# Two attention layers with two feed-forwards on one core: tokens turned by a transposing DMA, query products in three fp16 terms, GpSimd's normalisation in four stages

## The chip, the cores and the metric

The kernel runs on one core of a Trainium2 chip, as one launch. The metric is the device time of the launch in microseconds (us), the median of several runs. The engines are named as the profile names them: PE is TensorE (PEld its weight loads), DVE is VectorE, ACT is ScalarE, POOL is GpSimd, and SP is SyncE, which here only issues DMAs.

## The reference, cut to what matters

Eight batches of 512 tokens, each 256 wide, go through two layers. Every layer adds a cross-attention (16 heads of 16, keys and values from a context of 512 tokens) and then a feed-forward of 1024 hidden units to the residual. Both read a layer norm of the residual.

```
x = x + xattn0(layernorm(x), ctx, mask)     # softmax(q k^T / 4) v, then w_O
x = x + ffn0(layernorm(x))                  # router keeps 4 of 16 blocks of 64, relu
x = x + xattn1(layernorm(x), ctx)
x = x + ffn1(layernorm(x))                  # exact gelu
...
def _layernorm(x, axis=-1, eps=1e-05):
    m = jnp.mean(x, axis=axis, keepdims=True)
    v = jnp.var(x, axis=axis, keepdims=True)
    return (x - m) / jnp.sqrt(v + eps)
```

Each product that reads `layernorm(x)` needs it with the 256 features on the partitions, while the norm itself is taken with the tokens on the partitions. So every normalised batch is turned (transposed) once for the attention and once for the feed-forward.

## The kernel before, in words

**Runs, groups, steps and slots.** A run `r` is one batch in one layer: 0 to 7 are the batches in the first layer, 8 to 15 in the second. A run's 16 heads are four groups `g`, 64 groups in all. The order of all engines is written out by hand: a step `t` handles one group at each stage of a software pipeline, and has eight slots `s`. Group `g` has its query scores in step `g`, its key scores and exponentials in step `g + 3`. Every engine is programmed with the same loop over `t` and `s` and works through its own instructions strictly in order; semaphores alone hold it back. Step `t` can be found in the trace by PE's one small matmul of the row maxima (`max_rows`, L598), in slot 1 of the step: the 38th of them is step 38.

**What a run does and when.** For run `r` the attention's statistics are in step `4r - 4` (`STATS`), its turn in step `4r - 3` (`TURN`, slots 0 and 4), its query and key products in steps `4r - 2` and `4r - 1` (`PROJ`; `project`, query in slot 0, key in slot 4), its value product in `4r` and `4r + 1`, its output product in `4r + 8` and `4r + 9`. In the first layer the feed-forward runs beside the attention of later runs: statistics in step `4r + 9` (`F_STATS`), turn in step `4r + 10` (`F_TURN`, slots 3 and 5), router logits in slot 1 of `4r + 11`, first products (`first_product`, eight a run) from `4r + 12` on, each followed by its second product (`second_product`) three slots or more later. The second layer's feed-forwards come after the attention, in a tail from step 66 on (`TAIL`), one run a step. There they have PE almost to themselves: each slot has one first product and twelve matmuls of a second product.

**Turning the tokens.** POOL's `normalise` (L1178 to L1191) writes the normalised tokens `xn` in fp32. PE transposes them against an identity in halves of four 128x128 blocks (`turn`, L606) into a PSUM bank. ACT copies a half out: `turned_x` (L802) to `xnT` for the attention, `turned_xf` (L808) to `xraw` for the feed-forward, scaled by 2048. For the feed-forward POOL then splits each half in an fp16 high and low part (`token_halves`, L1227 and L1229) in `xnTf`. The feed-forward's products (L677, L651) are three fp16 terms over two halves of the 256 features, six matmuls of 512 columns; the weights are split the same way, scaled by powers of two that DVE works out (`part_maxima`, `whole_maxima`, `all_scales`). The query product (L619, `xnT` by `wq`) is fp32 and has two matmuls, which the profile lists as four records.

**Banks and queues.** PSUM has a ring of seven banks (five while feed-forward sums occupy two) for scores, products and turns alike; a table written at build time (`turn_tables`) says which bank each use takes and whose use must be drained before. SP issues nearly all DMAs: rows of the split queries and keys out to DRAM and back as heads (`rows_out` L427, `rows_in` L442), the softmax sums (`sums_in` L455, `recs_out` L459, `normal_in` L465), and contexts. It, too, works in order and stops at a wait.

Of the kernel before, what the change touches and what calls it, by code (L numbers as in the profile page):

```python
# [34 lines left out]
def merged(nc, ins, out, B, S, D, FF):  # L35
# [115 lines left out]

    def scales_at(t):

        return W_AT.index(t - 5) if t - 5 in W_AT else None
# [8 lines left out]
    def slot_turns(t, s):  # L163
# [11 lines left out]
        r = at_step(t, TURN)  # L175
        if r is not None and s in (0, 4):
            yield ("x", r, s // 4), "act", 0
        if project_at(t, s) is not None:
            yield ("p", *project_at(t, s)), "act", 1
        r = ffn_at(t, F_TURN, -1)  # L180
        if r is not None and s in (3, 5):
            yield ("y", r, s // 4), "act", 0
# [64 lines left out]
    XTURN = [KF["x" if kind == "a" else "y", r, 1] for _, (kind, r) in XSEQ]  # L247

    with ExitStack() as ctx:
# [26 lines left out]
        xnT = sb("xnT", [P, KT, S], F32)  # L276
# [26 lines left out]
        xraw = sb("xraw", [P, KT, 2 * P], F32)  # L303
# [4 lines left out]
        xnTf = sb("xnTf", [P, 2, 2, KT, S], F16)  # L308
        hT = sb("hT", [P, 3, 2, S], F16)
        piece_max = sb("piece_max", [P, 2, 4], F32)  # L310
        part_max = sb("part_max", [P, 2, 4], F32)
        whole_max = sb("whole_max", [4, 1], F32)
        largest = sb("largest", [P, 2, 4], F32)
        power = sb("power", [P, 2, 4], F32)
        inverse = sb("inverse", [P, 2, 4], F32)
        up = sb("up", [P, 2, 4], F32)
        down = sb("down", [P, 2, 4], F32)
# [14 lines left out]
        onesf = probs[:, 2, 1, 0:P]  # L332

# [18 lines left out]
        whi, wlo, xfhi, xflo = sem("whi"), sem("wlo"), sem("xfhi"), sem("xflo")  # L352
        hhi, hlo = sem("hhi"), sem("hlo")
        piece, part, scaled, upd = sem("piece"), sem("part"), sem("scaled"), sem("upd")
        SCALED = (9, 16)
# [18 lines left out]
        def _(sp):  # L374
# [11 lines left out]
            def load_wq(l):  # L386
                if l > 0:
                    sp.wait_ge(kfilled, KF["p", B - 1, 1, 0] + 1)
                sp.dma_start(wq[:, :, :], ins["wq"][l].rearrange("(k p) c -> p k c", p=P)).then_inc(wq_in, 16)
# [95 lines left out]
            for t in range(T_FIRST + 1, T_LAST + 1):  # L485
                r = at_step(t, LOAD)
                if r is not None and 0 < r < B:
                    load_x(r)

# [22 lines left out]
                if g is not None and g % 2 == 1:  # L512
                    sums_in(g // 2)
                if t in W_AT:
                    load_w(W_AT.index(t))
                r = at_step(t, PROJ - 1)
                if r is not None and r > 0:
                    load_c(r)
                if t == TB * B + PROJ - 2:
                    load_wq(1)  # L520
# [16 lines left out]
        def _(pe):  # L537
# [62 lines left out]
            def turn(key, kind, r, half_):  # L600

                pe.wait_ge(xnd, TB * XI[kind, r] + 2 * half_ + 2)
                bank = bank_of((key, r, half_))
# [6 lines left out]
            def project(r, m, kind):  # L610
                if m == 0 and kind == 0:
                    pe.wait_ge(wq_in, 16 * (layer_of(r) + 1))
                    pe.wait_ge(kdrained, KD["x", r, 1] + 1)
# [3 lines left out]
                bank = bank_of(("p", r, m, kind))  # L617
                for k in range(KT):
# [27 lines left out]
            def logits(r):  # L646
                pe.wait_ge(wlo, 1)
                pe.wait_ge(xflo, 2 * (r + 1))
                bank = bank_of(("l", r))
                for m, (a, b, k) in enumerate((a, b, k) for a, b in ((0, 0), (0, 1), (1, 0)) for k in range(KT)):  # L650
                    last = pe.matmul(bank[0:NB, :], rw[:, a, k, :], xnTf[:, r % 2, b, k, :], start=(m == 0), stop=(m == 5))  # L651
# [16 lines left out]
            def first_product(r, c):  # L668
                if c == 0:
                    pe.wait_ge(xflo, 2 * (r + 1))  # L670
# [5 lines left out]
                for m, (a, b, k) in enumerate((a, b, k) for a, b in ((0, 0), (0, 1), (1, 0)) for k in range(KT)):  # L676
                    last = pe.matmul(bank, w1[:, a, k, c * P:(c + 1) * P], xnTf[:, r % 2, b, k, :],  # L677
# [23 lines left out]
            def largest_turned(l):  # L701
                pe.wait_ge(part, 3 * (l + 1))
                bank = bank_of(("w", l))
                pe.transpose(bank[0:4, 0:P], part_max[:, l, :], ident_sb[:, :]).then_inc(qfilled, 1)

            def largest_spread(l):
                emptied(("w", l))
                bank = bank_of(("u", l))
                pe.matmul(bank[:, 0:4], whole_max[:, :].to_broadcast([4, P]), ident_sb[0:4, 0:4],
                          start=True, stop=True).then_inc(qfilled, 1)  # L710

            def step(t, masked):
                for s in range(8):
# [13 lines left out]
                    r = at_step(t, TURN)  # L727
                    if r is not None and s in (0, 4):
                        turn("x", "a", r, s // 4)
                    if project_at(t, s) is not None:  # L730
                        project(*project_at(t, s))
                    r = ffn_at(t, F_TURN, -1)
                    if r is not None and s in (3, 5):
                        turn("y", "f", r, s // 4)
# [50 lines left out]
        def _(act):  # L785
# [12 lines left out]
            def turned_x(r, half_):  # L798
                act.wait_ge(kfilled, KF["x", r, half_] + 1)
                if r > 0:  # L800
                    act.wait_ge(kfilled, KF["p", r - 1, 1, 0] + 1)
                act.copy(xnT[:, :, 2 * half_ * P:(2 * half_ + 2) * P].rearrange("p k (t c) -> p t k c", t=2),  # L802
                         ps[:, BANK["x", r, half_], :].rearrange("p (t k c) -> p t k c", t=2, k=KT)).then_inc(kdrained, 1)

            def turned_xf(r, half_):
                act.wait_ge(kfilled, KF["y", r, half_] + 1)
                need(act, xflo, 2 * r + half_, 2 * r + half_)
                act.activation(xraw[:, :, :].rearrange("p k (t c) -> p t k c", t=2),  # L808
                               ps[:, BANK["y", r, half_], :].rearrange("p (t k c) -> p t k c", t=2, k=KT), ACT.Copy,
                               scale=X_SCALE).then_inc(kdrained, 1)  # L810

            def projected(r, m, kind):
# [3 lines left out]
                act.activation(q32[:, :], ps[:, BANK["p", r, m, kind], :], ACT.Identity,  # L816
# [509 lines left out]
```

## Time and profile before

| what | value |
|---|---|
| time, median of 3 runs (lowest to highest) | 1337.32 us (1337.2 to 1337.42) |
| the profiled execution's own time | 1337.85 us |
| its span in the profile | 1336.0 us |
| mean granted clock of TensorE | 0.991 of full speed |
| PE busy | 1239.1 us, 93% |
| DVE busy | 852.5 us, 64% |
| ACT busy | 806.5 us, 60% |
| POOL busy | 610.2 us, 46% |

The shares are means over the start (to about 45 us), the first layer (to about 870 us), the second layer's attention (to about 1150 us) and the tail. An engine's busy time counts its instructions, not its waits. PE's matmuls overlap, so what a group of matmuls takes of PE is read from its start to the start of the next group, not from its busy time.

### The profile page before, as it was taken

What the parts mean: (1) busy time and instruction counts of PE and PEld (TensorE: products, weight loads), DVE (VectorE), ACT (ScalarE), POOL (GpSimd) and SP (SyncE); (2) the same over time, 40 slices, a digit from 0 to 9 for tenths busy, and PEclk for the clock granted to TensorE, in tenths of its full rate; (3) what the DMA queues carried; (4) which work ended last, traced back from release to release, by engine and by line L of the source; (5) the groups of instructions that cost most, each with busy time, mean ns of one, the idle gap of its engine ahead of it and who ended that gap; (6) DMA issues with size and microseconds to landing.
All of it is one profiled execution on the core that took longest, in us unless ns stands there. A gap on an engine that the chain in (4) does not pass through costs nothing. (4 is left out here: it accounts for less than half of the span.)

```text
span 1336.0 us, 22415 instructions
## 1 busy us (share of the span) xinstructions
PE 1239.1 (93%) x7620; PEld 501.6 (38%) x7676; DVE 852.5 (64%) x1643; ACT 806.5 (60%) x1491; POOL 610.2 (46%) x741
## 2 busy tenths in 40 slices
PE   4799999999999999999999999989999998999998
PEld 1222324333343333433334333332232332467665
DVE  3898876576565655656656565678787788344343
ACT  1277675555555556555555655667677678865664
POOL 7335863644536455354443543336452210554450
PEclk9799999999999999999999999999999999999999
DMA  6543444332323314233141332424344351110000
GB/s 172 142 111 102 118 131 123 87 82 70 100 48 84 85 59 102 61 84 81 60 104 39 84 77 61 116 66 116 90 122 113 90 116 57 42 33 33 17 33 32
DMA packets 103284, 111.63 MB, mean 84 GB/s; under 512 B 19456, under 2 KB 81664, under 8 KB 103168
## 3 DMA queue, kind: packets, MB, share of 16 engines
q1 hardware_dynamic: 90272, 92.32, 27.3%
q10 hardware_dynamic: 12896, 17.84, 4.1%
q8 instruction: 64, 1.05, 0.3%
q14 instruction: 52, 0.43, 0.1%
HBM read 63.21 MB, written 46.66 MB: 82 GB/s over the span
## 5 line engine op out<-in xcount | busy, mean ns | idle before, releaser
L926 DVE TENSOR_REDUCE nmax<-ps 128x1 bf16<-128x512 f32 x1024 | 652.7, 686 | 348.1 <-PE ps L562 346.1
L790 ACT ACTIVATE probs<-ps 128x512 f32<-128x512 f32 x1024 | 551.5, 596 | 407.2 <-PE ps L577 406.6
L591 PE MATMUL ps_o<-probs,v_sb 128*32 128x512 f32 x2048 | 273.3, 604 | 9.8 <-ACT oraw L822 6.0
L562 PE MATMUL ps<-stack 48*128 48x512 f16 x1024 | 217.2, 384 | 13.9 <-DMA stack<-img 8.4
L695 PE MATMUL ps<-w,hT 128*128 128x256 f16 x1536 | 209.1, 274 | 8.2 <-DVE x_sb L979 4.8
L577 PE MATMUL ps<-stack 49*128 49x512 f16 x1024 | 203.7, 386 | 13.4 <-ACT probs L790 4.4
L677 PE MATMUL ps<-xnTf,w 128*128 128x512 f16 x768 | 187.1, 380 | 4.4 <-ACT probs L790 3.4
L577 PEld LDWEIGHTS ps<-stack 49*128 49x128 f16 x1024 | 49.8, 93 | 328.4 <-issue 154.8
L695 PEld LDWEIGHTS ps<-w,hT 128*128 128x128 f16 x1536 | 136.2, 98 | 94.3 <-issue 58.4
L1236 POOL CAST hT<-h 128x512 f16<-128x512 f32 x64 | 39.0, 610 | 181.4 <-ACT h L845 181.4
L971 DVE SCALAR_TENSOR_TENSOR hT<-h,up,hT 128x512 f16<-128x512 f32 x64 | 53.7, 839 | 105.6 <-ACT hT L853 105.5
L1212 POOL CAST qhl<-q 128x512 f16<-128x512 f32 x64 | 39.2, 612 | 149.9 <-ACT q L816 146.5
L677 PEld LDWEIGHTS ps<-xnTf,w 128*128 128x128 f16 x768 | 69.8, 98 | 89.1 <-issue 17.9
L848 ACT ACTIVATE h<-ps,b,down 128x512 f32<-128x512 f32 x64 | 49.7, 777 | 64.2 <-PE ps L677 64.2
L1178 POOL TENSOR_SCALAR rstd<-mv 128x4 f32<-128x4 f32 x32 | 7.7, 241 | 170.4 <-DVE mv L961 170.1
L1221 POOL TENSOR_TENSOR oT<-num,rbc 128x512 f32<-128x512 f32 x32 | 40.6, 1269 | 95.4 <-DMA num<-oscr 90.1
L562 PEld LDWEIGHTS ps<-stack 48*128 48x128 f16 x1024 | 57.5, 95 | 54.5 <-DVE nmax L926 15.5
L1214 POOL TENSOR_TENSOR qhl<-q,qhl 128x512 f16<-128x512 f32 x64 | 74.1, 1158 | 5.2
L1238 POOL TENSOR_TENSOR hT<-h,hT 128x512 f16<-128x512 f32 x64 | 74.0, 1156 | 5.2
L1191 POOL TENSOR_SCALAR xn<-x_sb,rstd 128x256 f32<-128x256 f32 x128 | 73.5, 586 | 5.5 <-issue 5.2
L619 PE MATMUL ps<-cT,wk 128*128 128x512 f32 x128 | 65.1, 632 | 9.3 <-DMA cT<-in_ctx 9.3
L630 PE MATMUL ps<-wv,cT 128*128 128x256 f32 x256 | 66.5, 404 | 3.9 <-DVE nmax L926 3.9
(107 smaller groups left out, 1131.9 us busy)
## 6 DMA issues: line engine op xcount, KB each, us to landing
img<-qhl SPq DMA_DIRECT2D x192, 128.0 KB
stack<-img SPq DMA_DIRECT2D x62, 384.0 KB, 5.9
oscr<-oraw ACTq DMA_DIRECT2D x64, 256.0 KB, 4.0
rbc<-rscr SPq DMA_DIRECT2D x32, 256.0 KB
num<-oscr SPq DMA_DIRECT2D x32, 256.0 KB
cT<-in_ctx SPq DMA_DIRECT2D x15, 512.0 KB, 3.7
x_sb<-in_x SPq DMA_DIRECT2D x8, 512.0 KB, 4.7
out<-x_sb SPq DMA_DIRECT2D x8, 512.0 KB, 2.9
```

Source lines behind the costliest of these rows:

```text
L562: last = pe.matmul(out_ap, stack[rows, q, qt * P:(qt + 1) * P], stack[rows, k, :], start=True, stop=not masked)
L577: last = pe.matmul(out_ap, stack[rows, k, kt * P:(kt + 1) * P], stack[rows, q, :], start=True, stop=not masked)
L591: last = pe.matmul(ps_o[32 * j:32 * (j + 1), :], v_sb[:, r % 2, kt * H + (g % TB) * G + j, :], probs[:, n % 3, j, :], start=(kt == 0), sto ...
L619: last = pe.matmul(bank, (wq, wk)[kind][:, k, m * P:(m + 1) * P], xnT[:, k, :] if kind == 0 else cT[:, k, :], start=(k == 0), stop=(k == K ...
L630: last = pe.matmul(bank[:, tt * D:(tt + 1) * D], cT[:, k, at], wv[:, k, :], start=(k == 0), stop=(k == KT - 1))
L677: last = pe.matmul(bank, w1[:, a, k, c * P:(c + 1) * P], xnTf[:, r % 2, b, k, :], start=(m == 0), stop=(r >= B and m == 5))
L695: last = pe.matmul(ps_t[:, y_bank(r) + tt // 2, tt % 2, :], hT[:, n % 3, a, tt * P:(tt + 1) * P], w2[:, b, c, :], start=(c == 0 and m == 0 ...
L790: act.activation(probs[:, e % 3, j, :], ps[:, BANK["e", g, kt, j], :], ACT.Exp, scale=1.0 / DH**0.5).then_inc(kdrained, 1)
L926: dve.tensor_reduce(nmax[:, g % 2, c:c + 1], ps[:, BANK["s", g, qt, pair, a], :], AX_X, ALU.max).then_inc(qdrained, 1)
L1191: pool.tensor_scalar(xn[:, tt, :], x_sb[:, rows_of(r) + tt, :], rstd[:, 2, tt:tt + 1], rstd[:, 1, tt:tt + 1], ALU.add, ALU.mult).then_inc( ...
L1214: pool.tensor_tensor(qhl[:, kind, 1, :], q32[:, :], qhl[:, kind, 0, :], ALU.subtract).then_inc(qlo, 1)
L1238: pool.tensor_tensor(hT[:, n % 3, 1, :], h32[:, n % 2, :], hT[:, n % 3, 0, :], ALU.subtract).then_inc(hlo, 1)
```

## The change

The tokens are turned by a DMA. POOL's `normalise` now makes `xn` scaled by 2048, then an fp16 high part and a low part with the tokens still on the partitions (`xh`, 128 x 2048 fp16), and one DMA on SP's queue with `transpose=True` writes its sixteen 128x128 blocks turned into `xaT` (attention) or `xfT` (feed-forward). PE's `turn`, ACT's two copies and POOL's `token_halves` go, except for the attention of run 0, which is turned by PE as before. The query product of runs 1 to 15 becomes three fp16 terms, six matmuls; its weights are scaled and split by POOL (`query_weights`, once a layer), for which the scales of `wq` are worked out in a third round of DVE's and PE's small scale operations at the start. `normalise` is cut in four stages (statistics to factors, four `xn`, high part, low part) that stand in slots of their own, and the feed-forward's statistics and averages move from slots 4 to 7 and the next step's slot 0 to slots 1 to 6 of the same step.

```diff
+    def stage_at(t, s):
+
+        r = at_step(t, STATS)
+        if r is not None and s in (4, 6, 7):
+            return "a", r, (4, 6, 7).index(s)
+        r = at_step(t, STATS + 1)
+        if r is not None and s == 0:
+            return "a", r, 3
+        r = at_step(t, F_STATS)
+        if r is not None and r < B and s in (6, 7):
+            return "f", r, s - 6
+        r = at_step(t, F_STATS + 1)
+        if r is not None and r < B and s in (0, 2):
+            return "f", r, 2 + s // 2
+        r = ffn_at(t, F_TURN, -1)
+        if r is not None and r >= B and s < 4:
+            return "f", r, s
+        return None
...
+            def turn(kind, r):
+
+                i = XI[kind, r]
+                sp.wait_ge(xhlo, i)
+                if kind == "a" and r > 1:
+                    sp.wait_ge(kfilled, KF["p", r - 1, 1, 0] + 1)
+                if kind == "f" and r > 1:
+                    sp.wait_ge(kfilled, KF["h", r - 2, NC - 1] + 1)
+                dst = xaT[:, :, :, :, :] if kind == "a" else xfT[:, r % 2]
+                sp.dma_start(dst.rearrange("p t h k c -> p (t h k) c"), xh[:, :, :, :].rearrange("p t h d -> p (t h d)"),
+                             transpose=True).then_inc(xtd, 16)
...
+                if kind == 0 and r > 0:
+                    for i, (a, b, k) in enumerate((a, b, k) for a, b in ((0, 0), (0, 1), (1, 0)) for k in range(KT)):
+                        last = pe.matmul(bank.rearrange("p (t c) -> p t c", t=TB), wqh[:, a, k, m * P:(m + 1) * P],
+                                         xaT[:, :, b, k, :], start=(i == 0), stop=(i == 5))
...
             def logits(r):
                 pe.wait_ge(wlo, 1)
-                pe.wait_ge(xflo, 2 * (r + 1))
+                pe.wait_ge(xtd, 16 * XI["f", r])
...
-                    last = pe.matmul(bank, w1[:, a, k, c * P:(c + 1) * P], xnTf[:, r % 2, b, k, :],
+                    last = pe.matmul(bank.rearrange("p (t c) -> p t c", t=TB), w1[:, a, k, c * P:(c + 1) * P], xfT[:, r % 2, :, b, k, :],
...
-                    r = ffn_at(t, F_TURN, -1)
-                    if r is not None and s in (3, 5):
-                        turn("y", "f", r, s // 4)
...
+                if stage == 2 and i > 0:
+                    pool.wait_ge(xnd, TB * (i + 1))
+                    need(pool, xtd, 16 * (i - 1), i - 1)
+                    pool.tensor_copy(xh[:, :, 0, :], xn[:, :, :]).then_inc(xhhi, 1)
+                if stage == 3 and i > 0:
+                    pool.wait_ge(xhhi, i)
+                    pool.tensor_tensor(xh[:, :, 1, :], xn[:, :, :], xh[:, :, 0, :], ALU.subtract).then_inc(xhlo, 1)
```

The lines in the rows below are those of each kernel's own file. On PE, slots 2 to 5 of step 38 (run 7's feed-forward is turned there, `ident_sb` and `xn`; the scores are `ps<-stack`, the first product `xnTf,w`, the second `w,hT`) stood so before:

```order
L677 MATMUL ps<-xnTf,w 128x512 x6
L682 MATMUL ps<-penT,spread 128x512
L577 MATMUL ps<-stack 128x512 x2
L562 MATMUL ps<-stack 128x512 x2
L606 MATMUL ps<-ident_sb,xn 128x128 x4
L591 MATMUL ps_o<-probs,v_sb 32x512 x4
L577 MATMUL ps<-stack 128x512 x2
L562 MATMUL ps<-stack 128x512 x2
L619 MATMUL ps<-cT,wk 128x512 x2
L577 MATMUL ps<-stack 128x512 x2
L562 MATMUL ps<-stack 128x512 x2
L695 MATMUL ps<-w,hT 128x256 x3
```

and the same place now:

```order
L729 MATMUL ps<-xfT,w 128x512 x6
L734 MATMUL ps<-penT,spread 128x512
L619 MATMUL ps<-stack 128x512 x2
L604 MATMUL ps<-stack 128x512 x2
L633 MATMUL ps_o<-probs,v_sb 32x512 x4
L619 MATMUL ps<-stack 128x512 x2
L604 MATMUL ps<-stack 128x512 x2
L671 MATMUL ps<-cT,wk 128x512 x2
L619 MATMUL ps<-stack 128x512 x2
L604 MATMUL ps<-stack 128x512 x2
L747 MATMUL ps<-w,hT 128x256 x6
```

The turn is gone from between scores and `ps_o`, and the second product's six matmuls stand together, where a second turn had parted them.

On SP, the DMAs from step 38 on stood so before (`den` are the softmax sums, `img` the split rows, `stack` the heads):

```order
L427 DMA img<-qhl 8x16x512 x3
L455 DMA den<-oscr 128x1x32
L427 DMA img<-qhl 8x16x512 x3
L459 DMA rscr<-rec 128x32
L442 DMA stack<-img 48x8x512 x2
```

and now:

```order
L459 DMA img<-qhl 8x16x512 x3
L487 DMA den<-oscr 128x1x32
L450 DMA_TRANSPOSE xfT<-xh 128x16x128
L459 DMA img<-qhl 8x16x512 x3
L491 DMA rscr<-rec 128x32
L474 DMA stack<-img 48x8x512 x2
```

The feed-forward's transposing DMA stands behind the sums and ahead of the key's rows. The attention's stands at the head of its step, ahead of the sums' reciprocals.

On POOL, the part of run 7's feed-forward in steps 37 and 38 stood so before, from the end of step 37 (`oT` is the attention's division, `qhl` the split query or key, `hT` the split hidden units):

```order
L1221 TENSOR_TENSOR oT<-num,rbc 128x512
L1178 TENSOR_SCALAR rstd<-mv 128x4
L1180 TENSOR_SCALAR rstd<-mv 128x4
L1182 TENSOR_TENSOR rstd<-rstd,half 128x4
L1191 TENSOR_SCALAR xn<-x_sb,rstd 128x256 x4
L1212 CAST qhl<-q 128x512
L1214 TENSOR_TENSOR qhl<-q,qhl 128x512
L1236 CAST hT<-h 128x512
L1238 TENSOR_TENSOR hT<-h,hT 128x512
L1227 CAST xnTf<-xraw 128x2x256
L1229 TENSOR_TENSOR xnTf<-xraw,xnTf 128x2x256
```

and now:

```order
L1249 TENSOR_SCALAR rstd<-mv 128x4
L1251 TENSOR_SCALAR rstd<-mv 128x4
L1253 TENSOR_TENSOR rstd<-rstd,half 128x4
L1265 TENSOR_SCALAR xn<-x_sb,rstd 128x256 x4
L1302 TENSOR_TENSOR oT<-num,rbc 128x512
L1270 CAST xh<-xn 128x4x256
L1293 CAST qhl<-q 128x512
L1295 TENSOR_TENSOR qhl<-q,qhl 128x512
L1273 TENSOR_TENSOR xh<-xn,xh 128x4x256
L1308 CAST hT<-h 128x512
L1310 TENSOR_TENSOR hT<-h,hT 128x512
```

The factors and `xn` moved ahead of the division, and the two splits of twice the length stand on either side of the split query.

## Rows read from the trace of the kernel before

**Rows 1.** Two stretches of 40 us: PE, PEld, DVE, ACT, POOL busy us; clock; DMA share; GB/s.

```profile
640.00:680.00 40.00, 38.53 (x231) 14.99 (x236) 23.45 (x43) 23.27 (x45) 21.16 (x26) 1.00 0.20 61
960.00:1000.00 40.00, 37.50 (x235) 12.77 (x237) 32.42 (x60) 28.17 (x57) 23.31 (x32) 1.00 0.49 118
```

**Rows 2.** PE in order of time, steps 37 to 39: start us, us, instructions.

```profile
717.22 0.66 PE L606 MATMUL ps<-ident_sb,xn 128*128 128x128 f32 x4
717.76 1.47 PE L677 MATMUL ps<-xnTf,w 128*128 128x512 f16 x6
719.38 0.39 PE L577 MATMUL ps<-stack 49*128 49x512 f16 x2
...
737.51 1.98 PE L619 MATMUL ps<-xnT,wq 128*128 128x512 f32 x4
739.43 0.39 PE L577 MATMUL ps<-stack 49*128 49x512 f16 x2
...
745.49 0.63 PE L606 MATMUL ps<-ident_sb,xn 128*128 128x128 f32 x4 [0.56 <-ACT probs L790]
746.05 1.07 PE L591 MATMUL ps_o<-probs,v_sb 128*32 128x512 f32 x8
...
750.67 0.63 PE L606 MATMUL ps<-ident_sb,xn 128*128 128x128 f32 x4
751.13 0.49 PE L695 MATMUL ps<-w,hT 128*128 128x256 f16 x3
...
760.94 1.46 PE L651 MATMUL ps<-xnTf,rw 128*16 128x512 f16 x6
```

**Rows 3.** PE in order of time in the second layer, steps 53 and 54.

```profile
994.66 0.63 PE L606 MATMUL ps<-ident_sb,xn 128*128 128x128 f32 x4 [0.53 <-DVE x_sb L942]
995.23 0.39 PE L577 MATMUL ps<-stack 49*128 49x512 f16 x2
...
1001.90 1.96 PE L619 MATMUL ps<-xnT,wq 128*128 128x512 f32 x4 [0.53 <-ACT probs L790]
```

**Rows 4.** PE in order of time in the tail.

```profile
1152.74 2.76 PE L677 MATMUL ps<-xnTf,w 128*128 128x512 f16 x12 [1.01 <-POOL xnTf L1229]
...
1180.76 0.60 PE L606 MATMUL ps<-ident_sb,xn 128*128 128x128 f32 x4
1181.20 1.46 PE L677 MATMUL ps<-xnTf,w 128*128 128x512 f16 x6
...
1194.66 1.46 PE L677 MATMUL ps<-xnTf,w 128*128 128x512 f16 x6
```

**Rows 5.** SP's queue, step 38: start us, us of issuing, DMA.

```profile
749.60 0.62 SPq L455 DMA_DIRECT2D den<-oscr  x1
```

**Rows 6.** POOL in order of time: steps 52, 65 and 67.

```profile
983.94 2.16 POOL L1191 TENSOR_SCALAR xn<-x_sb,rstd 128x256 f32<-128x256 f32 x4 [0.18 <-issue]
...
1144.17 2.17 POOL L1191 TENSOR_SCALAR xn<-x_sb,rstd 128x256 f32<-128x256 f32 x4 [0.17 <-issue]
...
1178.77 2.82 POOL L1201 TENSOR_TENSOR x_sb<-x_sb,b_b 128x1024 f32<-128x1024 f32 x1
```

**Rows 7.** POOL's groups: line, form, count, busy us, mean ns, idle before.

```profile
L1229 POOL TENSOR_TENSOR xnTf<-xraw,xnTf 128x512 f16<-128x512 f32 x32 | 37.0, 1155 | 2.6
...
L1227 POOL CAST xnTf<-xraw 128x512 f16<-128x512 f32 x32 | 20.0, 624 | 32.5 <-ACT xraw L808 32.5
...
L1162 POOL TENSOR_SCALAR w1raw<-w1raw,up 128x256 f32<-128x256 f32 x16 | 14.8, 924 | 0.0
```

**Rows 8.** DMA: a queue's packets, MB and share; issues, KB each, median us to landing.

```profile
q1 hardware_dynamic: 90272, 92.32, 27.3%
...
stack<-img SPq DMA_DIRECT2D x62, 384.0 KB, 5.9
...
cT<-in_ctx SPq DMA_DIRECT2D x15, 512.0 KB, 3.7
...
rscr<-rec SPq DMA_DIRECT2D x32, 16.0 KB, 1.4
```

More of the change, by code:

```diff
@@ L488, in _ @@
                     load_x(r)
+                r = at_step(t, TURN)
+                if r is not None and r > 0:
+                    turn("a", r)
+                r = ffn_at(t, F_TURN, -1)
+                if r is not None and r >= B:
+                    turn("f", r)
                 for m in range(2):
@@ L513, in _ @@
                     sums_in(g // 2)
+                r = ffn_at(t, F_TURN, -1)
+                if r is not None and r < B:
+                    turn("f", r)
                 if t in W_AT:
                     load_w(W_AT.index(t))
+                if t == 2:
+                    load_wq(1)
                 r = at_step(t, PROJ - 1)
@@ L519, in _ @@
                 if t == TB * B + PROJ - 2:
-                    load_wq(1)
                     load_wk()
@@ L598, in max_rows, with first_turn @@
                 pe.matmul(bank[0:G * TB, 0:P], nmax[:, g % 2, :], identb[:, :], start=True, stop=True).then_inc(kfilled, 1)
[L600 to L603 removed]
+            def first_turn(half_):
+                pe.wait_ge(xnd, 2 * half_ + 2)
+                bank = bank_of(("x", 0, half_))
                 for tt in range(2):
@@ L701, in largest_turned @@
             def largest_turned(l):
-                pe.wait_ge(part, 3 * (l + 1))
+                pe.wait_ge(part, PARTS[l])
                 bank = bank_of(("w", l))
-                pe.transpose(bank[0:4, 0:P], part_max[:, l, :], ident_sb[:, :]).then_inc(qfilled, 1)
+                pe.transpose(bank[0:5, 0:P], part_max[:, l, :], ident_sb[:, :]).then_inc(qfilled, 1)
             def largest_spread(l):
@@ new lines, in normalise @@
+            def normalise(kind, r, stage):
+                i = XI[kind, r]
+                if stage == 0:
+                    pool.wait_ge(mvd, TB * (i + 1))
+                    pool.tensor_scalar(rstd[:, 0, :], mv[:, :, 1], EPS, X_SCALE**-2, ALU.add, ALU.mult).then_inc(var1, 1)
+                    need(pool, xnd, TB * i, i)
+                    pool.tensor_scalar(rstd[:, 2, :], mv[:, :, 0], -1.0, None, ALU.mult).then_inc(negd, 1)
+                    pool.wait_ge(var1, i + 1)
+                    pool.tensor_tensor(rstd[:, 1, :], rstd[:, 0, :], half[:, :], ALU.pow).then_inc(rsd, 1)
+                if stage == (1 if i > 0 else 0):
+                    pool.wait_ge(negd, i + 1)
+                    pool.wait_ge(rsd, i + 1)
+                    if i == 1:
+                        pool.wait_ge(kfilled, KF["x", 0, 1] + 1)
+                    if i > 0:
+                        need(pool, xhlo, i - 1, i - 1)
+                        before_kind, before_r = XSEQ[i - 1][1]
+                        if before_kind == "f" and before_r < B:
+                            pool.wait_ge(qfilled, QF["t", before_r] + 1)
+                    for tt in range(TB):
+                        pool.tensor_scalar(xn[:, tt, :], x_sb[:, rows_of(r) + tt, :], rstd[:, 2, tt:tt + 1], rstd[:, 1, tt:tt + 1],
+                                           ALU.add, ALU.mult).then_inc(xnd, 1)
+                if stage == 2 and i > 0:
[5 more added lines that the diff above has]
+                    pool.tensor_tensor(xh[:, :, 1, :], xn[:, :, :], xh[:, :, 0, :], ALU.subtract).then_inc(xhlo, 1)
```

264 lines of the change are left out of this document (131 added, 133 removed).

## The prediction

> **What bounds the kernel now.** I read the page first, then the stretches of 40 us, then PE in order of time. The stretches show PE busy 38.5 of 40 us beside the first layer's feed-forward and 37.5 of 40 in the second layer's attention, at full clock, with DVE next at 32.4 and everything else below 29 [rows 1]. In order of time PE's groups follow each other without a gap over most of a step [rows 2], and in the tail they do so throughout, as the step from turn to first product shows [rows 4]. So PE sets the time, and an instruction taken off PE is worth what it takes between its start and the next group's, as long as what replaces it arrives before PE needs it. DVE, ACT and POOL have room. I therefore count PE first, then look for the places where PE would wait for a turned batch.
>
> **What PE loses.** The change takes away 62 of 64 half turns and shortens 30 query products.
>
> - Attention turns of runs 4 to 11, beside the feed-forward: from 717.22 to 717.76 a half takes 0.54 us [rows 2]; 16 halves, 8.6 us.
> - Those of runs 12 to 15, in the second layer alone: 0.57 us each [rows 3]; 8 halves, 4.6 us. Runs 2 and 3 at the same price: 4 halves, 2.3 us. Run 1's lie in the start, where PE waits anyway: nothing.
> - Feed-forward turns of runs 0 to 7: 0.56 and 0.46 us for the two halves [rows 2]; 8.2 us.
> - Those of runs 9 to 15, in the tail: 0.44 us each [rows 4]; 14 halves, 6.2 us. Run 8 stands at the tail's start and is reckoned below.
> - Query products: an fp32 one takes 1.92 us to the next scores (737.51 to 739.43). Six fp16 matmuls of 512 columns take 1.62 us in the same position (717.76 to 719.38) [rows 2]. So the gain is 0.30 us, not the difference of the arithmetic; 30 products, 9.0 us.
>
> That is 38.9 us of PE's own time. Ahead of some turns PE also sat idle for a bank: 0.53 us at 10 halves (runs 3 and 12 to 15) [rows 3], 0.56 us at 8 [rows 2], together 9.8 us. With the turn gone this wait may go, or may pass to the scores that take the bank next, since DVE and ACT are no faster. I count half, 4.9 us.
>
> Moving operands of `first_product`, `logits` and the query product now come in four pieces of 128 columns. No row shows such an operand. The price lies between nothing and 0.27 us a matmul: a turn of four 128-column pieces takes 0.54 us where one 512-column matmul of the six takes 0.27 [rows 2]. I take nothing, since instructions, columns and weights stay as many; it is a rival below.
>
> **What the others gain or lose.** ACT loses 62 copies, off the path. POOL loses 32 casts of 0.624 and 32 subtractions of 1.155 us (57 us) and gets 31 of each at twice the length, 1.25 and 2.31 us (110 us), and twice a scaling, a cast and a subtraction of `wq` (about 1.85 + 0.62 + 1.16 us by width) [rows 7]. POOL's busy time goes from 46% to about 51%, which by itself costs nothing. In step 38 the subtraction stands ahead of a hidden split; that split feeds a second product two slots on, and slips by less than a microsecond. I charge 1 us in all for the single delays, the split of `wq` among them, and the third round of scales in the start. It lies beside the wait for the first heads; without that cover its dozen small operations would cost some 3 us.
>
> **The one unknown: how long the turning DMA takes.** No row shows a transposing DMA. It moves 512 KB. A plain 512 KB load lands in 3.7 us; that is the lower bound. For the upper, SP's queue spent 27.3% of 16 engines' span on 90,272 packets, 65 ns each on one engine. 2,048 pieces of 256 bytes, at that price on 16 engines, are 8.3 us, and with the shortest landing, 1.4 us, 9.7 us [rows 8]. I take 6 us, nearest to the 5.9 us of the 384 KB pair that is also issued on SP and lands in SBUF in many pieces [rows 8]. Against it stand the gaps between issue and need, D being the landing time:
>
> - First layer, feed-forward (8 runs): SP reaches it behind the sums, at 749.60 + 0.62 = 750.2 [rows 5]; POOL is done by then. PE needs it for the logits, at 760.94 less the 1.0 us of turns and a 0.56 us wait that go: 759.4 [rows 2]. Room 9.2 us.
> - Second layer, attention (4 runs): `xn` ends at 986.1, plus 1.25 and 2.31 is 989.7 [rows 6, 7]. PE needs it for the query product at 1001.90, less two turns with their waits (2.2 us): 999.7 [rows 3]. Room 10.0 us. In the first layer steps are longer, and the room larger.
> - Tail (runs 10 to 15): behind `xn` come the high part (1.25), `add_bias` (2.82, begun at 1178.77 before) and the low part (2.31), so issue at 1185.2 [rows 6, 7]; need at 1194.66 less 0.9, 1193.8 [rows 4]. Room 8.6 us.
> - Tail's start (run 8): no room. `xn` ends at 1146.34; 3.56 us of splits and D follow, so the first product starts at 1149.9 + D instead of 1152.74 [rows 4, 6]. With 6 us that loses 3.2 us. Here PE idled for POOL before, and will idle for the DMA now.
>
> Behind a waiting transposing DMA on SP stand, in step 38, the key's rows and the heads of the next run, which PE first needs in step 40; at the attention's place stand the sums' reciprocals, which wait for DVE longer than this one for POOL. I price both at nothing; they would cost what D exceeds a step by.
>
> **Sum.** 38.9 + 4.9 - 3.2 - 1.0 = 39.6 us off the profiled execution's 1337.85 gives 1298.2. That execution lies 0.5 us above the median, so 1298 us is the forecast. With D = 3.7 and all waits gone it is 38.9 + 9.8 - 0.9 - 1.0 = 46.8, or 1291; with D = 9.7 and no wait gone, 38.9 - 6.9 (start) - 8 x 0.5 - 6 x 1.1 - 1.0 = 20.4, or 1317.
>
> **Rivals.**
>
> *The DMA comes late (slower).* Beyond 10 us every further microsecond of D costs 19: 8 logits, 4 queries, 6 tail steps and the start. The 42.8 us gained are used up at about D = 11. If the sixteen blocks go one after the other, each like the smallest transfer at 1.4 us [rows 8], D is 22.4 us; the stalls are 8 x 13.2 + 4 x 12.4 + 6 x 13.8 + 19.6 = 258 us, and the time is about 1550 us. For it: nothing in the trace shows blocks going side by side. Against: a plain 512 KB load takes 3.7 us, far less than 32 loads of 16 KB in a row would at 1.4 us [rows 8]. Chance 0.15.
>
> The Trainium skill speaks for this rival: "VectorE: DVE Perf Modes", section "The three transpose paths", gives 1309 ns for a 128x128 bf16 block by the DMA against 390 ns on TensorE. Sixteen in a row would be an estimated 20.9 us, and the sum by it some 1525 us. Against that, "DMA: Bandwidth & Descriptors", section "Latency and other measured facts", has 261 GB/s for a transposing DMA, by which 512 KB take an estimated 2 us beside a fixed cost of about 2, and the sum would be near 1296. No run here shows either yet.
>
> *Four pieces slow the matmuls (slower).* 768 first products, 48 of the logits and 180 of the queries are 996 matmuls; 43 ns on each would eat the gain. At half the upper bound, 0.13 us, the time is 1428 us. Against: the same count of columns. Chance 0.04.
>
> *DVE takes over in the second layer.* Its 32.4 of 40 us [rows 1] would have to become the bound once PE drops about 1.7 us in a run of 56. PE's 37.5 becomes 36.3, still above. If it happened, 4.6 us of turns, 2.4 of queries and the 2.1 of counted waits there would not come, and the time would be 1307 us. Chance 0.10, inside the range.
>
> *Gains and stalls cancel.* D between 10.5 and 11.2 us: 1335 to 1340 us. Chance 0.03.
>
> **How the numbers follow.** A run of three tells 0.2%, 2.7 us, from no change. The forecast case has 0.68 with its own range 1291 to 1317; with DVE's case, faster has 0.78, same 0.03, slower 0.19. The range goes from 1286 (some further waits gone) up to 1333, which adds the D between 9.7 and 11; above it lie the two slower cases.
>
> **What would show it.** Right: no L606 but run 0's eight; PE's query product 1.6 us to the next scores; steps 37 to 41 about 3 us shorter per four; the issue of each transposing DMA to its landing near 6 us; at the tail's start a wait of PE for it of some 3 to 5 us. Wrong: PE waits at the logits or at slot 0 of steps 4r - 2, which means D above 9 us; first products longer than 1.3 us for six, which means the pieces cost; or waits for ACT and DVE ahead of scores that grow by what the turns gave back.

## The result and the profile after

The changed kernel takes 1301.8 us (median of four runs, 1300.08 to 1303.69) against 1337.37 (four runs, 1337.2 to 1339.22): a ratio of 0.9727, interval 0.9712 to 0.9743. Forecast were 1298 us and a range of 1286 to 1333. The profiled execution took 1301.51 us, span 1299.8.

The page of the changed kernel, its engines, its packets and its busiest DMA queue:

```profile
PE 1204.0 (93%) x7442; PEld 473.9 (36%) x7491; DVE 865.3 (67%) x1651; ACT 777.3 (60%) x1429; POOL 659.9 (51%) x745
...
DMA packets 167761, 127.84 MB, mean 98 GB/s; under 512 B 83936, under 2 KB 146144, under 8 KB 167648
...
q1 hardware_dynamic: 154752, 108.58, 35.0%
```

POOL's 51% and PE as the busiest engine are as forecast. The queue has 64,480 more packets than in [rows 8]: 31 transposing DMAs, 2,080 packets each. Its share of the span rises from 27.3 to 35.0%, which is 90 us of 16 engines, or 2.9 us for each. The issues of the changed kernel, with the median us from issue to landing:

```profile
xfT<-xh SPq DMA_TRANSPOSE x16, 4.3
xaT<-xh SPq DMA_TRANSPOSE x15, 4.6
```

This is D. PE in order of time in steps 37 to 39 of the changed kernel answers to [rows 2]:

```profile
716.10 1.47 PE L666 MATMUL ps<-xaT,wqh 128*128 128x512 f16 x6
717.50 0.39 PE L619 MATMUL ps<-stack 49*128 49x512 f16 x2
...
720.78 1.47 PE L729 MATMUL ps<-xfT,w 128*128 128x512 f16 x6
...
722.40 0.39 PE L619 MATMUL ps<-stack 49*128 49x512 f16 x2
722.63 0.38 PE L604 MATMUL ps<-stack 48*128 48x512 f16 x2
722.94 1.06 PE L633 MATMUL ps_o<-probs,v_sb 128*32 128x512 f32 x8
...
737.04 1.45 PE L703 MATMUL ps<-xfT,rw 128*16 128x512 f16 x6
```

The turn that stood between scores and `times_v`, with its 0.56 us for a bank, is gone (722.63 to 722.94). The first product takes 1.62 us to the next scores as before, so four-piece operands cost nothing. The logits wait for nothing. The query product takes 1.40 us, where I had put 1.62.

To see where the time went, take the start of the small matmul of `max_rows` in slot 1 as the mark of each step (64 rows a kernel), and subtract. Microseconds, before and after, and the terms of my sum sorted into the same stretches:

| stretch | before | after | difference | my sum |
|---|---|---|---|---|
| start to step 12 | 201.6 | 206.7 | +5.1 | -5.0 |
| steps 12 to 44 (runs 4 to 11 beside the feed-forward) | 658.1 | 626.6 | -31.6 | -22.5 |
| steps 44 to 64 (runs 12 to 15) | 272.9 | 265.4 | -7.5 | -9.1 |
| step 64 to the end (tail) | 203.3 | 201.1 | -2.2 | -3.0 |
| span | 1336.0 | 1299.8 | -36.2 | -39.6 |

Run 0's feed-forward turn, in step 10, counts to the start here. The forecast came near for a reason that is not in it, and in that by luck: steps 12 to 44 gave 9 us more, and the start gave 10 us less. In the start, 6.1 us were added in one interval, steps 10 to 11; step 10 itself came only 1.0 us earlier than before. POOL, ACT and PE of the changed kernel there:

```profile
172.59 1.28 POOL L1302 TENSOR_TENSOR oT<-num,rbc 128x512 f32<-128x512 f32 x1 [1.98 <-DMA num<-oscr]
173.86 0.93 POOL L1220 TENSOR_SCALAR w1raw<-w1raw,up 128x256 f32<-128x256 f32 x1
...
177.60 1.03 POOL L1270 CAST xh<-xn 128x1024 f16<-128x1024 f32 x1
178.60 1.15 POOL L1290 TENSOR_TENSOR q<-q,rowany 128x512 f32<-128x512 f32 x1
...
181.75 0.69 ACT L863 ACTIVATE q<-ps,bqk 128x512 f32<-128x512 f32 x1 [4.19 <-POOL qhl L1295]
182.50 0.61 PE L619 MATMUL ps<-stack 49*128 49x512 f16 x2 [4.29 <-ACT q L863]
```

Read it upward. PE waits for a bank that ACT empties, ACT for the buffer `q32` that `parts` reads, and `parts` stands on POOL behind the division, the last column block of the weights' cut (173.86 to 177.60) and the new high part. The granted clock is lower behind this wait. Two stretches of 20 us of the changed kernel, engines as in [rows 1]; the second holds the tail's start:

```profile
180.00:200.00 20.00, 16.66 (x85) 4.28 (x85) 9.64 (x21) 11.36 (x22) 10.62 (x9) 0.83 0.63 132
...
1120.00:1140.00 20.00, 19.98 (x119) 11.28 (x120) 9.72 (x11) 11.04 (x16) 11.44 (x11) 0.91 0.19 52
```

And PE, SP and POOL at that start, to be read beside [rows 4]:

```profile
1120.02 4.45 PE L729 MATMUL ps<-xfT,w 128*128 128x512 f16 x12 [3.20 <-DMA xfT<-xh]
...
1141.95 1.47 PE L729 MATMUL ps<-xfT,w 128*128 128x512 f16 x6 [0.75 <-DMA xfT<-xh]
```
```profile
1115.67 1.81 SPq L450 DMA_TRANSPOSE xfT<-xh  x1
1117.54 1.13 SPq L491 DMA_DIRECT2D rscr<-rec  x1
```
```profile
1125.76 1.27 POOL L1302 TENSOR_TENSOR oT<-num,rbc 128x512 f32<-128x512 f32 x1 [10.12 <-DMA num<-oscr]
```

Twelve matmuls that took 2.76 us take 4.45 behind an idle stretch of 3.20 us: part of them ran at the lower of the clock's two levels, 1.2 and not 2.4 GHz (the stretch's mean is 0.91 of full speed). The sums' reciprocals (L491), ready at 1108.6, went out behind the transposing DMA, and the division that follows them waited 10.12 us.

My theory is then: PE's time, taken off, comes off the kernel one for one; the turning DMA is covered everywhere but at step 10 and at the tail's start; and at these two places PE lost about 12 us to the order on POOL and SP. The rivals: the gain came from evictions and banks; the DMA is late in general; another engine took over in the second layer; the stage slots carry the gain.

### The profile page after: what moved, and what is told of

It reads as the page before. It is cut to its first block and busy times, and to the rows that moved or that the text cites. A ratio compares the mean times of both kernels' runs of the same rounds, so it can differ in the third digit from the quotient of the medians.

```text
span 1299.8 us, 21945 instructions
## 1 busy us (share of the span) xinstructions
PE 1204.0 (93%) x7442; PEld 473.9 (36%) x7491; DVE 865.3 (67%) x1651; ACT 777.3 (60%) x1429; POOL 659.9 (51%) x745
## 5 line engine op out<-in xcount | busy, mean ns | idle before, releaser
L604 PE MATMUL ps<-stack 48*128 48x512 f16 x1024 | 221.2, 387 | 17.9 <-DMA stack<-img 8.7
L729 PE MATMUL ps<-xfT,w 128*128 128x512 f16 x768 | 188.9, 383 | 7.3 <-DMA xfT<-xh 3.9
L1015 DVE SCALAR_TENSOR_TENSOR hT<-h,up,hT 128x512 f16<-128x512 f32 x64 | 65.3, 1021 | 91.8 <-ACT hT L899 91.8
L729 PEld LDWEIGHTS ps<-xfT,w 128*128 128x128 f16 x768 | 70.0, 98 | 97.4 <-issue 25.0
L1273 POOL TENSOR_TENSOR xh<-xn,xh 128x1024 f16<-128x1024 f32 x31 | 68.7, 2217 | 1.3
```

What stands on the lines that cost most here:

```text
L604: last = pe.matmul(out_ap, stack[rows, q, qt * P:(qt + 1) * P], stack[rows, k, :], start=True, stop=not masked)
L729: last = pe.matmul(bank.rearrange("p (t c) -> p t c", t=TB), w1[:, a, k, c * P:(c + 1) * P], xfT[:, r % 2, :, b, k, :], start=(m == 0), st ...
L1015: dve.scalar_tensor_tensor(hT[:, n % 3, 1, :], h32[:, n % 2, :], up[:, 2, 3:4], hT[:, n % 3, 0, :], ALU.mult, ALU.subtract).then_inc(hlo, 1)
L1273: pool.tensor_tensor(xh[:, :, 1, :], xn[:, :, :], xh[:, :, 0, :], ALU.subtract).then_inc(xhlo, 1)
```

## The experiments

All are edits of the changed kernel. The profiled execution of each, in the same stretches:

| kernel | us, median | ratio to before, interval | steps 10-12 | 12-44 | 44-64 | tail |
|---|---|---|---|---|---|---|
| before | 1337.4 | | 31.3 | 658.1 | 272.9 | 203.3 |
| changed | 1301.8 | 0.9727 (0.9712-0.9743) | 37.4 | 626.6 | 265.4 | 201.1 |
| changed again (e11) | 1300.2 | 0.9716 (0.9698-0.9734) | 35.1 | 626.5 | 265.0 | 204.3 |
| e1 SP's order | 1302.4 | 0.9721 (0.9703-0.9739) | 35.8 | 626.5 | 267.1 | 202.8 |
| e2 POOL's order | 1295.9 | 0.9678 (0.9665-0.9692) | 36.5 | 626.5 | 265.0 | 201.8 |
| e3 runs 8, 9 early | 1295.1 | 0.9685 (0.9672-0.9699) | 35.8 | 626.5 | 266.4 | 195.0 |
| e4 all three | 1291.4 | 0.9655 (0.9641-0.9668) | 31.6 | 626.5 | 268.5 | 195.4 |
| e10 e2 and e3 | 1291.1 | 0.9651 (0.9631-0.9670) | 33.8 | 626.5 | 266.3 | 195.6 |
| e5 four terms | 1313.6 | 0.9807 (0.9780-0.9834) | 35.8 | 633.4 | 268.4 | 204.1 |
| e6 turn time back | 1321.2 | 0.9873 (0.9852-0.9894) | 36.3 | 640.9 | 268.6 | 202.0 |
| e7 turned twice | 1315.6 | 0.9823 (0.9806-0.9840) | 43.8 | 626.6 | 265.0 | 209.0 |
| e8 one piece, slot 7 | 1313.0 | 0.9800 (0.9784-0.9817) | 43.0 | 626.5 | 265.0 | 201.1 |
| e9 one piece, slot 4 | 1354.5 | 1.0126 (1.0111-1.0142) | 41.6 | 676.9 | 265.0 | 201.1 |

Steps 12 to 44 repeat within 0.1 us in every kernel that leaves them alone, so a difference there belongs to the edit. Steps 10 to 12 do not: where nothing in them was edited they took 35.1 to 37.4 us. In steps 44 to 64 the changed kernel took 265.4 and 265.0 us; the difference is 0.4 us in step 51.

**e6, PE's time alone.**

```diff
+                    if m == 0:
+                        for k in range(8):
+                            pe.transpose(bank[:, k % 4 * P:(k % 4 + 1) * P], ident_sb[:, :], ident_sb[:, :])
...
                 bank = bank_of(("l", r))
+                for k in range(8):
+                    pe.transpose(bank[:, k % 4 * P:(k % 4 + 1) * P], ident_sb[:, :], ident_sb[:, :])
```

> TensorE gets the turns' time back without their bank, eviction or wait: eight fp32 transposes of a constant into the bank that the next product overwrites, ahead of the first query product of runs 1 to 15 and of the logits of runs 0 to 7. Theory A (gain in each step = TensorE time removed, and bank waits on top in the first layer alone): a run of the first layer takes 2.1 us longer (78.96 to 81.1), one of the second 1.1 longer (53.9 to 55.0), together about 24 us, 1322 to 1327 us; what is left against the kernel before in a first-layer run, 83.04 - 81.1 = 1.9, is the query products' 1.04 and 0.9 of bank waits. Rival B (the gain came from the evictions and the banks that went with the turns): under 0.7 us per run, under 10 us in all.

PE of e6, a query product and the logits behind the constant transposes:

```profile
728.46 1.09 PE L667 MATMUL ps<-ident_sb 128*128 128x128 f32 x8
729.38 1.46 PE L669 MATMUL ps<-xaT,wqh 128*128 128x512 f16 x6
...
750.32 1.07 PE L706 MATMUL ps<-ident_sb 128*128 128x128 f32 x8
751.31 1.46 PE L708 MATMUL ps<-xfT,rw 128*16 128x512 f16 x6
```

They cost PE 0.92 and 0.99 us. Steps 12 to 44 hold eight of the first and seven of the second (run 0's logits are in step 11), 14.3 us in all, and grew by 14.3 us. In the second layer four of the first, 3.7 us, cost 3.2 against the first profile of the changed kernel and 3.6 against e11. The median is 19 to 21 us longer, a little under what I gave, and far from B. A microsecond of PE is worth a microsecond, or close to it, in both layers.

**e5, the price of a term.**

```diff
-... for a, b in ((0, 0), (0, 1), (1, 0)) for k in range(KT)):
+... for a, b in ((0, 0), (0, 1), (1, 0), (1, 1)) for k in range(KT)):
```

> The query products of runs 1 to 15 take a fourth term (low part by low part): eight matmuls instead of six, nothing else. Theory A (TensorE's time is the bound through both layers): 30 products x 0.43 us (two of six that take 1.30 us in a row) = 13 us more, 1313 to 1316 us, half of it in each layer. Rival B (in the second layer, where the turns' removal gave less than it should, another engine has become the bound): 7 us in the first layer and 0 to 3 in the second, 1308 to 1312.

Steps 12 to 44 grow by 6.9 us, 0.43 for each of 16 products; 44 to 64 by 3.0 (against e11, 3.4) of the 3.4 us that eight cost. The median is 12 to 13 us longer. Theory A; PE stays the bound in the second layer.

**e7, a later landing.**

```diff
+                sp.dma_start(idle[...], xh[...], transpose=True).then_inc(xtd, 16)
                 dst = xaT[:, :, :, :, :] if kind == "a" else xfT[:, r % 2]
```

> Ahead of each transposing DMA a second one of the same size goes to a tile that nobody reads, so that the one that counts is issued some 2.3 us later and lands 2.3 to 4.4 us later. Theory A (the landing is covered by 9.2 us in the first layer, 10.0 in the second and 8.6 in the tail): steps 12 to 60 take what they took; the loss is at step 10 (numerators later, about 2 us), at the start of the tail (3 to 4.4) and at run 9 (2 to 4): 1307 to 1313 us. Rival B (the late DMA: the landing is on the path in every run): 31 x 2.3 to 4.4 us = 71 to 136 us, 1373 to 1438.

Issue to landing in e7; PE's waits for a transposing DMA, run 3's query product and the only two of the tail; and the logits of run 0:

```profile
idle<-xh SPq DMA_TRANSPOSE x31, 4.4
xfT<-xh SPq DMA_TRANSPOSE x16, 4.8
xaT<-xh SPq DMA_TRANSPOSE x15, 5.1
```
```profile
167.66 1.46 PE L670 MATMUL ps<-xaT,wqh 128*128 128x512 f16 x6 [1.38 <-DMA xaT<-xh]
...
193.04 2.19 PE L707 MATMUL ps<-xfT,rw 128*16 128x512 f16 x5 [1.96 <-issue]
...
1128.79 4.25 PE L733 MATMUL ps<-xfT,w 128*128 128x512 f16 x12 [5.67 <-DMA xfT<-xh]
...
1153.35 2.74 PE L733 MATMUL ps<-xfT,w 128*128 128x512 f16 x6 [3.57 <-DMA xfT<-xh]
```

The one that counts is issued some 2 us later (behind 1.89 us of issuing at the tail's start) and takes 0.5 us more to land. Steps 12 to 64 do not move, nor do runs 10 to 15 wait. All the loss is at steps 10 to 12 (+6.4) and in the tail, at runs 8 and 9 (+7.9). The rooms of the prediction stand from step 12 on, and the DMA that is late in general is refuted as a rival. My 1307 to 1313 was 3 us short at 1315.6: at steps 10 to 12 I gave 2 us, and saw neither the wait of run 3's query product nor that ahead of run 0's logits.

**e1, e2, e3, e4, e10: the two places.** e1 takes the transposing DMAs that stand at the head of SP's step (the attention's and the tail's) and issues them behind `normal_in`, the loads of the sums' reciprocals and of the numerators; e2 moves one weight block; e3 moves two runs of the tail (times in `ffn_at` and `XSEQ`, the turns behind the sums on SP):

```diff
                     normal_in(g // 2)
+                r = at_step(t, TURN)
+                if r is not None and r > 0:
+                    turn("a", r)
...
```
```diff
-                    if W_AT[0] + 6 <= t < W_AT[0] + 6 + NC // 2 and s in (3, 7):
-                        weight_halves(0, 2 * (t - W_AT[0] - 6) + s // 4)
+                    c = 2 * (t - W_AT[0] - 6) + s // 4
+                    if s in (3, 7) and 0 <= c < NC - 1 or s == 7 and c == NC + 1:
+                        weight_halves(0, min(c, NC - 1))
```
```diff
-        return r if B <= r < RUNS else None
+        if tail_first < 0:
+            r = {61: B, 63: B + 1}.get(t - 2 - tail_first, r if r > B + 1 else None)
+        return r if r is not None and B <= r < RUNS else None
```

> On SP the transposing DMA of the attention runs, and that of the tail's runs, is issued behind the sums' reciprocals and the numerators of the step instead of ahead of them. Theory A (the 6.1 us lost between steps 10 and 11 of the changed kernel have two parts, numerators that come late because their DMAs stand behind the waiting transposing DMA on SP, and the last cut of the first layer's weights on GpSimd, which now stands between the division and the halves that the query product's eviction waits for): the division starts at about 170.6 instead of 172.6 us, the eviction's wait of 4.19 us falls by about 2, the first product of run 9 waits no more (0.75 us), and the time falls by 2 to 4 us, to 1298 to 1300 us. Rival B (SP's order is the whole of it): all of the 6.1 us come back, 1295. Rival C (what SP does later is covered, as the prediction had it): no change.

> GpSimd cuts the last column block of the first layer's weights in step 10, slot 7, instead of step 9, slot 7; nothing else is changed. Theory A: the query halves of run 3 come 3.7 us sooner (the six instructions from 173.86 to 177.60 us no longer stand ahead of them), the eviction's wait falls from 4.19 to about 0.5 us, TensorE keeps its clock there, and steps 10 to 11 take about 15 us instead of 20.2; the time falls by 4 to 6 us, to 1296 to 1298. Rival B (SP's order is the whole): 0 to 1 us. Rival C (the loss is the first use of the first layer's FF data, not GpSimd): no change.

> The feed-forward normalisation and turn of run 8 is moved from steps 64 and 65 to 61 and 62, that of run 9 from 65 and 66 to 63 and 64; what they read is final since step 45. Theory A (the tail starts late because run 8's turn lands 3.2 us after TensorE is free, the first twelve products then run at a lower granted clock, 1.7 us, and run 9 waits 0.75 us for its own turn): all three go, -5 to -6 us, 1296 to 1297. Rival B (TensorE is let go by something else a little later, ScalarE's last exponentials or the first Gelu): -1 to -3 us. Rival C (the earlier normalisation holds up steps 61 to 64, where GpSimd and VectorE have the attention's work): no gain, or up to 3 us slower.

> The three edits of the other kernels together: SP's order, GpSimd's last cut of weights in step 10, and the early normalisation and turn of runs 8 and 9. Theory A (the two losses are apart from each other): -5 to -6 us at step 10 and -5 to -6 at the tail, 1290 to 1292 us, 0.965 of the kernel before. Rival B (what is gained at step 10 is waited for later, in the steps up to 20): about 1296.

> GpSimd's last cut of weights in step 10 and runs 8 and 9 of the feed-forward early, with SP's order as in the changed kernel. Theory A (by itself SP's order brought no time; the other two add up): -5.9 - 6.8 us, 1289 to 1291 us, no slower than all three edits together. Rival B (SP's order holds the numerators up, and step 11 pays for it, as the profiled execution of the kernel with GpSimd's edit alone had it, 22.4 against 17.1 us): 1293 to 1296, slower than all three by 2 to 5 us.

In e1 the division starts at once (169.56 us), PE's wait falls from 4.29 to 1.98 us, and run 9's wait is gone, as theory A had it. But the time does not move. PE's row and the stretch behind it in e1:

```profile
179.44 0.39 PE L618 MATMUL ps<-stack 49*128 49x512 f16 x2 [1.98 <-ACT q L862]
```
```profile
180.00:200.00 20.00, 17.93 (x94) 4.83 (x97) 11.94 (x33) 12.15 (x24) 9.67 (x10) 0.83 0.70 166
```

The shorter wait is followed by the same lowered clock, 0.83, and steps 10 to 12 take 35.8 us, within the range of the unedited kernel. And the new order has a price in the second layer, where steps 44 to 64 take 267.1 us: the attention's DMA now goes out right behind two loads of 256 KB, holds SP for some 5 us, lands 7.7 us after its issue instead of 4.6 (median of fifteen), and PE waits for it. SP, PE and the issues of e1:

```profile
906.25 5.09 SPq L450 DMA_TRANSPOSE xaT<-xh  x1
```
```profile
915.00 1.46 PE L665 MATMUL ps<-xaT,wqh 128*128 128x512 f16 x6 [1.51 <-DMA xaT<-xh]
```
```profile
xaT<-xh SPq DMA_TRANSPOSE x15, 7.7
```

So rival C holds for the time, not for its reason: what SP does later is not covered there. e4 has the same order, and its steps 44 to 64 take 268.5 us, against 266.3 in e10. Why the landing is longer in that place, no run shows.

e2 gains 4 to 6 us in the median, theory A. Its profiled execution, at 1300.91 us the slowest of its five, does not show the gain: PE's wait at step 10 is down to 0.87 us, and the next one takes over. PE and SP of e2:

```profile
185.61 2.29 PE L703 MATMUL ps<-xfT,rw 128*16 128x512 f16 x5 [1.87 <-POOL w L1228]
```
```profile
181.06 2.75 SPq L450 DMA_TRANSPOSE xfT<-xh  x1
```

The row names POOL's weights. But `logits` waits only for the router's, long done, and for the turned batch, which SP began to issue at 181.06, 4.55 us before. So the first feed-forward run has no room either. I had it from step 38 for all eight. How often this wait lowers the clock I can't say from one profile of each.

e3 gains 5 to 7 us, theory A. The first products start without a wait, and at full clock (PE, and the stretches, of e3):

```profile
1112.85 2.76 PE L731 MATMUL ps<-xfT,w 128*128 128x512 f16 x12
```
```profile
1100.00:1120.00 20.00, 19.90 (x126) 7.87 (x119) 3.61 (x6) 18.36 (x33) 6.46 (x4) 1.00 0.30 69
1120.00:1140.00 20.00, 20.00 (x141) 13.69 (x140) 9.21 (x19) 11.57 (x16) 5.90 (x9) 1.00 0.04 15
```

Together they give 1291 us, with SP's order (e4) or without it (e10): the two losses are apart, and SP's order, its price in the second layer included, is worth nothing that these runs can tell. e4 and e10 beat both kernels, by 10 us and 47.

**e11, the changed kernel unedited.**

> The changed kernel once more, unedited, beside the two others: 1300 to 1303 us, ratio 0.971 to 0.974. Its step 10 to 11 should take about 20 us and TensorE's wait at the start of the tail be about 3.2 us again, if these losses belong to the program; if they belong to one execution, they differ.

PE waits 2.84 us at step 10 (4.29 in the first profile), 3.18 at the tail's start and 2.43 ahead of run 9 (0.75). The places belong to the program; the size at step 10 and at run 9 varies between executions.

**e8 and e9, the slots.** I had taken the four stages for a mere sharing out of POOL's work. Both kernels run them one after another, e8 in slot 7 for the attention and e9 in slot 4; the feed-forward's and the tail's stand in slot 0 of their turn step in both:

```diff
-        if r is not None and s in (4, 6, 7):
-            return "a", r, (4, 6, 7).index(s)
+        if r is not None and s == 4:
+            return "a", r
...
-                        normalise(*stage_at(t, s))
+                        for stage in range(4):
+                            normalise(*stage_at(t, s), stage)
```

> GpSimd's normalisation back in one piece: its four stages follow one another at the last of the attention's slots of before (step STATS, slot 7), at slot 0 of the feed-forward's turn step, and at slot 0 in the tail; the sums and widths are the same. Theory A (the pieces only share out 7 us of GpSimd work that nobody waits for closely): hidden halves and query halves come up to 4.5 us later, behind a cover of about 5, so 0 to +8 us, 1302 to 1310. Rival B (the split carries the gain: each piece held up in front of the halves is a stall of TensorE): 2 x 8 runs x about 4.5 us, 1350 to 1375. Rival C (the tail gains by it, as stages there follow without gaps): up to 3 us faster.

> The normalisation in one piece again, now where the kernel before had its call: step STATS, slot 4 for the attention (run 0 too), slot 0 of the turn step for the feed-forward and the tail; the four stages follow one another there. In the first such kernel run 0's normalisation had been moved to slot 7, and 8.1 of its 11 us stood before step 1. Theory A (the pieces carry nothing in the regular steps): steps 12 to 60 take what they took in the changed kernel, step 1 comes at 44 us as there, steps 10 to 12 lose 0 to 6 us more, 1302 to 1308 us. Rival B (the split is worth something that the wrong slot covered up): over 1310.

The text for e8 is wrong in one thing: the kernel before had its call in slot 4. e8 also moves run 0's normalisation, so that step 1 comes at 51.98 instead of 43.89 us; the rest of its loss is steps 10 to 12, and steps 12 to 44 don't move. That looked like theory A. e9 refutes it: 1354.5 us, slower than the kernel before, with 6.4 us lost in each of steps 12, 16 and so on to 40 (the first 6.6, the third 5.4) and nothing in the others. POOL and PE of e9, step 36:

```profile
730.47 0.20 POOL L1243 TENSOR_SCALAR rstd<-mv 128x4 f32<-128x4 f32 x1 [7.12 <-DVE mv L999]
...
734.40 1.04 POOL L1264 CAST xh<-xn 128x1024 f16<-128x1024 f32 x1
735.52 2.12 POOL L1267 TENSOR_TENSOR xh<-xn,xh 128x1024 f16<-128x1024 f32 x1
737.59 0.61 POOL L1302 CAST hT<-h 128x512 f16<-128x512 f32 x1
```
```profile
739.48 0.82 PE L741 MATMUL ps<-w,hT 128*128 128x256 f16 x3 [3.67 <-POOL hT L1304]
740.23 1.94 PE L627 MATMUL ps_o<-probs,v_sb 128*32 128x512 f32 x8
```

7.1 us of normalisation stand ahead of the hidden split of slot 5, whose second product PE reaches 3.67 us too early, and the eight matmuls behind take 1.94 us instead of 1.06. In the changed kernel the split runs between stages 0 and 1, at 691.18, and PE doesn't wait. So the attention's new halves are free in the table's slots, and in one piece in slot 7 (e8), but not in slot 4: stages 1 to 3 two to four slots earlier cost 50 us (most of the rest of e9's loss is in steps 10 to 12). It is the place that counts, and not the cutting in four.

## Why the prediction was right, and where its steps failed

- **PE sets the time, and its time comes off almost one for one.** Shown by e5 and e6 in both layers. The 29.9 us of turns stand. So DVE did not take over in the second layer, though a part of the gain is lost there to waits.
- **Query products, mis-sized.** I took 1.62 us from the first products, and overlooked that a seventh matmul, that of `spread`, stands between those and the next scores. By their own row the queries take 1.40, so the gain is 0.52 and not 0.30 us: 15.6 us in all, not 9.0.
- **Bank waits, half right.** Steps 36 to 40 and 53 to 57, before and then after (length of the stretch, PE busy us, and the rest as in [rows 1]):

```profile
699.46:782.50 83.04, 78.97 (x483) 30.28 (x491) 49.88 (x104) 47.78 (x91) 38.88 (x46) 1.00 0.29 75
988.51:1044.42 55.91, 52.28 (x319) 16.41 (x317) 44.49 (x78) 39.55 (x79) 19.25 (x22) 1.00 0.42 106
```
```profile
679.65:758.61 78.96, 75.82 (x473) 28.46 (x479) 49.87 (x104) 45.98 (x87) 41.73 (x46) 1.00 0.36 89
957.95:1011.89 53.94, 50.25 (x313) 15.33 (x313) 44.06 (x79) 38.71 (x77) 22.52 (x27) 1.00 0.45 119
```

  In the first, PE's idle time falls from 4.07 to 3.14 us: the 0.56 goes for good, and more beside it, 0.93 where I counted 0.28. In the second it does not fall (3.63 and 3.69): the 1.06 ahead of two turns is gone, but 0.53 still stands ahead of a query product, and waits of the key scores for ACT's exponentials grow from 0.44 to 1.33. There the wait passed to the next taker, as I had feared for both. Over eight runs the idle time explains 5.2 us and the queries 3.5, together nearly all of the 9.1 us by which steps 12 to 44 beat my sum.
- **D.** I took 6 us; it is 4.3 to 4.6, nearest to the plain 512 KB load's 3.7, though 7.7 in e1's place behind two loads. The estimate from the Trainium skill, "DMA: Bandwidth & Descriptors", section "Latency and other measured facts", some 4 us, agrees with the trace. Sixteen blocks at the 1309 ns of the Trainium skill, "VectorE: DVE Perf Modes", section "The three transpose paths", an estimated 20.9 us, do not: by the landing, a block has at most 0.29 us here. The rival that gains and stalls cancel had its D too low: by my own terms a D of 10.5 gives some 1327 us, and 1335 to 1340 takes about 11.
- **Rooms.** Those of steps 12 to 64 and of runs 10 to 15 hold a further 2.5 us (e7), but those of the second layer are used up by e1's order (1.51 us of wait). Run 0's logits have none (e2, e7); I took their room from a later step.
- **The tail's start.** Forecast was a first product 3.2 us later than before, with D = 6. PE had waited 1.01 us there already, so that is a wait of 4.2 us; with the 4.3 us that D is, the same sum gives a wait of 2.5. It is 3.20, and I left out the lower clock behind it (1.7 us) and run 9's wait (0.75 to 2.43). Run 8's rows are final some 24 steps earlier, and turning them earlier removes all of it (e3).
- **"I charge 1 us in all for the single delays": the step that failed.** Steps 10 to 12 alone take 4 to 6 us more than before. I looked at one place on POOL (step 38) and not at the step where the division, the last weight cut, the new high part and the queries' halves meet. The medians of e2 (4 to 6 us shorter) and of e10 (4 us shorter than e3) show that POOL's order makes it; the one profile of e2 shows the wait at step 10 down to 0.87 us and the next one in its place.
- **POOL at 51% "by itself costs nothing".** Right for the slots that the change uses, but not for the reason given. e9 gives POOL the same work (660 us) and loses 53 us. I had no rival for it; had the stages stood in one piece in slot 4, the forecast would have had the wrong sign.

## What to carry to other kernels

Work that is moved to an engine with room is free or not by its place in that engine's queue: list for each step what stands behind it, and who waits, not for one sample step but for the first and last ones too, where setup and drain share the queue. Price the same instruction from its own row, not from a neighbour's with another follower. A turn by DMA is worth it where the landing, 4.5 us here for 512 KB, is covered; where it isn't, issue it earlier, if the data are ready. A change of order on one queue is to be followed through all stages: e1 gave PE a shorter wait at one place and new ones at another.

## What the runs showed of the hardware

- Issuing a transposing DMA holds SP for 1.8 to 2.8 us in the rows of the changed kernel and of e2 (plain ones 0.62 in [rows 5], 1.13 for L491), and for 5.09 us in e1's row. The Trainium skill, "Perfetto Trace Analysis", section "DMA Instruction — HWDGE (DVE, Sync)", says that the profiled span of such an instruction ends with the sequencer's push of its semaphore, and that the moving of the data is not in it; the rows agree, as the data land 4.3 to 4.6 us after its start. What is queued behind it on SP starts that much later (L491 at 1117.54).
- The landing of a transposing DMA differs with its place in SP's queue: 4.6 us in the median at the head of the step, 7.7 us right behind the loads of reciprocals and numerators (e1), 7.4 us in e4.
- An idle TensorE can pay twice. Behind waits of 1.98 to 4.29 us the mean granted clock of the stretches of 20 us was 0.83 to 0.91, the lower level for a part of them (twelve matmuls in 4.45 instead of 2.76 us). A shorter wait need not cost less: 0.83 stands behind the 4.29 us and behind e1's 1.98 us.
